# Dense token experts against routed token stages: route, experts on gathered rows, and a combine stage whose gathers add into the shared part

## The chip, the core and the metric

The kernel runs on one core of a Trainium2 chip. The core has five engines with queues of their own: TensorE (PE, matmuls and transposes, with PEld its weight loads), VectorE (DVE), ScalarE (ACT), GpSimd (POOL) and SyncE (SP). Transfers between the device's memory and the core's run on 16 DMA engines; SP, ACT and POOL issue them. The metric is the device time of the whole program in microseconds (us), the median of several runs. The profile is one execution, taken apart by the hardware profiler.

## The reference

The program is a small tower: a token stage that maps 3000 tokens of 640 inputs to 512, a linear attention layer, and a routed feed-forward layer. Only the first of the three is touched. Cut to it:

```python
nx = _ln(xk.reshape(-1, d * K), ln_pre_g, ln_pre_b)          # 3000 x 640
shared = _swiglu(nx, shared_w12, shared_w3)                  # 640 -> 2 x 128 -> 512
logits = nx @ router_w.T + router_b                          # 8 experts
probs = jax.nn.softmax(logits, -1)
w, idx = jax.lax.top_k(probs, TOPK)                          # TOPK = 2
w = w / (jnp.sum(w, -1, keepdims=True) + 1e-20)
combine = jnp.sum(jax.nn.one_hot(idx, E, dtype=nx.dtype) * w[..., None], axis=1)
hid = jnp.einsum('td,efd->tef', nx, experts_w12)
gate, val = jnp.split(hid, 2, axis=-1)
eo = jnp.einsum('teh,eoh->teo', jax.nn.silu(gate) * val, experts_w3)
routed = jnp.einsum('teo,te->to', eo, combine)
out = _ln(shared + routed, ln_post_g, ln_post_b)             # 3000 x 512
```

Written so, every token goes through all 8 experts and the result is weighted with zeros for 6 of them.

## The kernel before, in words

`build()` calls the stages one after the other; each opens its own semaphores and ends with a barrier of all engines: `moe_phase(..., "tok")` (tiles `tok_*`), `kv_phase` (`kv_*`), `query_phase` (`q_*`), `moe_phase(..., "ffn")` (`ffn_*`, `rt_*`), `expert_phase` (`ex_*`) and `combine_phase` (`cb_*`).

The token stage is dense, as the reference is written. Its 3000 tokens are 8 batches `b` of 3 tiles of 125 rows. For each batch the PE runs a fixed loop over 9 experts `c` (8 and the shared one, all of whose weights stay in the core once they are split): `gate_up` is 30 matmuls of 128x376 (two halves, 5 blocks of 128 inputs, three products of high and low parts each, lines 76 to 78 in the helper `three`), `down` is 9 matmuls of 125x512. Operands are split into a high part of type fp32r and the rest, the low part. ACT does silu and rounds to the high part, DVE multiplies and takes the low part, and DVE adds each expert's result into `tok_acc`, weighted by `tok_comb` (line 747), which is zero where the expert isn't chosen. Beside it, spread over the loop of the batch before by the function `at_time`, stand the transposes of the next batch (line 418), its layer norm (statistics line 602, normalise line 618), router and choice. SP loads x (lines 305, 321, 339) and weights (line 312); POOL stores the result `h` (line 393).

The routed feed-forward layer later in the program already has the form that the change gives the token stage. Its `moe_phase(..., "ffn")` stores the normalised rows (line 318) and loads the next ones behind them, POOL scatters the tokens' ids into a list by expert (line 387); `expert_phase` makes tables on DVE, loads ids (line 1630), gathers rows with an indirect DMA (line 1639) and runs units of rows through the weights of one expert, whose number SP reads with a value load (a register filled from a tile) ahead of line 1590; `combine_phase` gathers the two rows of each token (line 1887) and DVE adds them, weighted (line 1896).

## Time and profile before

| what | us |
|---|---|
| median of 3 runs (lowest, highest) | 2646.47 (2645.03, 2651.49) |
| span of the profiled execution, which is its own time | 2649.2 |
| token stage: span from the start to the first instruction of `kv_phase` | 636.81 |
| PE busy over the span | 2238.7 (85%) |
| DVE, ACT, POOL busy | 1548.3, 932.7, 254.4 |

A line of a window view gives, for a stretch of the span, the busy time of each engine with its number of instructions, the TensorE clock that was granted (1.00 is 2.4 GHz, 0.50 is 1.2 GHz; a value between is a mean), the busy share of the DMA engines and the rate. A line of the timeline gives the start, the duration, engine, line of the code, operation, result and operands with their shapes, the count of instructions that were put together, and in brackets how long the engine stood idle just before and what released it. SPq, ACTq and POOLq are the queues' own instructions, such as the issue of a DMA, which takes far less time than the transfer itself. Durations of matmuls overlap: their starts tell the pace.

### The profile page before, as it was taken

What the parts mean: (1) busy time and instruction counts of PE and PEld (TensorE: products, weight loads), DVE (VectorE), ACT (ScalarE), POOL (GpSimd) and SP (SyncE); (2) the same over time, 40 slices, a digit from 0 to 9 for tenths busy, and PEclk for the clock granted to TensorE, in tenths of its full rate; (3) what the DMA queues carried; (4) which work ended last, traced back from release to release, by engine and by line L of the source; (5) the groups of instructions that cost most, each with busy time, mean ns of one, the idle gap of its engine ahead of it and who ended that gap; (6) DMA issues with size and microseconds to landing.
All of it is one profiled execution on the core that took longest, in us unless ns stands there. A gap on an engine that the chain in (4) does not pass through costs nothing. (4 is left out here: it accounts for less than half of the span.)

```text
span 2649.2 us, 38045 instructions
## 1 busy us (share of the span) xinstructions
PE 2238.7 (85%) x13126; PEld 2020.8 (76%) x13126; DVE 1548.3 (58%) x3518; ACT 932.7 (35%) x1736; POOL 254.4 (10%) x311
## 2 busy tenths in 40 slices
PE   4999999992899599999999993766789499999950
PEld 3899989992687499999999992656678489999940
DVE  4666667663776465555555553545556566666634
ACT  3333323320443343333333331322223156666620
POOL 0000000000001000000000000111112122221135
PEclk9999999996899799999999997888899799999975
DMA  4200000002232421110111003211110167777736
GB/s 118 75 27 27 27 27 10 7 10 84 91 129 103 133 82 55 56 52 6 56 55 55 2 13 105 77 51 45 38 35 13 62 215 236 243 240 236 236 114 204
DMA packets 116578, 228.53 MB, mean 86 GB/s; under 512 B 23924, under 2 KB 40996, under 8 KB 116436
## 3 DMA queue, kind: packets, MB, share of 16 engines
q1 hardware_dynamic: 76580, 145.82, 16.6%
q0 software_dynamic: 32272, 58.49, 7.3%
q10 hardware_dynamic: 7584, 22.40, 2.5%
q8 instruction: 80, 1.31, 0.2%
q14 instruction: 62, 0.51, 0.1%
HBM read 168.99 MB, written 57.53 MB: 86 GB/s over the span
## 5 line engine op out<-in xcount | busy, mean ns | idle before, releaser
L76 PE MATMUL tok_gu<-tok_x_hi,tok_w_hi 128*128 128x376 f32 x720 | 243.7, 338 | 0.0
L78 PE MATMUL tok_gu<-tok_x_hi,tok_w_lo 128*128 128x376 f32 x720 | 240.0, 333 | 0.0
L77 PE MATMUL tok_gu<-tok_x_lo,tok_w_hi 128*128 128x376 f32 x720 | 239.6, 333 | 0.0
L76 PE MATMUL ex_gu<-ex_x_hi,ex_w_hi 128*128 128x256 f32 x744 | 210.8, 283 | 3.8 <-issue 3.8
L78 PE MATMUL ex_gu<-ex_x_hi,ex_w_lo 128*128 128x256 f32 x744 | 210.8, 283 | 0.0
L77 PE MATMUL ex_gu<-ex_x_lo,ex_w_hi 128*128 128x256 f32 x744 | 210.1, 282 | 0.0
L76 PE MATMUL q_qp<-q_x_hi,q_wq_hi 128*128 128x376 f32 x512 | 172.1, 336 | 36.5 <-DVE q_wq_lo L1432 34.8
L78 PE MATMUL q_qp<-q_x_hi,q_wq_lo 128*128 128x376 f32 x512 | 172.3, 337 | 0.0
L77 PE MATMUL q_qp<-q_x_lo,q_wq_hi 128*128 128x376 f32 x512 | 172.0, 336 | 0.0
L1410 ACT ACTIVATE q_rel<-q_qp,q_bias 128x376 f32<-128x376 f32 x128 | 73.6, 575 | 263.5 <-PE q_qp L78 263.5
L76 PE MATMUL q_wp<-q_wo_hi,q_a_hi 128*125 128x512 f32 x384 | 161.2, 420 | 0.1
L1444 DVE TENSOR_SCALAR q_ex<-q_qp,q_bias 128x376 f32<-128x376 f32 x128 | 77.8, 608 | 138.2 <-ACT q_rel L1410 137.7
L78 PE MATMUL q_wp<-q_wo_hi,q_a_lo 128*125 128x512 f32 x384 | 151.7, 395 | 0.0
L77 PE MATMUL q_wp<-q_wo_lo,q_a_hi 128*125 128x512 f32 x384 | 151.6, 395 | 0.0
L76 PE MATMUL ffn_gu<-ffn_x_hi,ffn_w_hi 128*128 128x376 f32 (+1 forms) x384 | 137.5, 358 | 4.1 <-DVE rt_next L704 4.1
L76 PEld LDWEIGHTS ex_gu<-ex_x_hi,ex_w_hi 128*128 128x128 f32 x744 | 135.4, 182 | 5.8 <-issue 4.4
L552 ACT ACTIVATE tok_sil<-tok_gu 128x375 f32<-128x375 f32 x72 | 34.8, 483 | 295.0 <-PE tok_gu L78 295.0
L76 PEld LDWEIGHTS tok_gu<-tok_x_hi,tok_w_hi 128*128 128x128 f32 x720 | 135.2, 188 | 1.7
L77 PEld LDWEIGHTS ex_gu<-ex_x_lo,ex_w_hi 128*128 128x128 f32 x744 | 135.5, 182 | 1.2
L77 PEld LDWEIGHTS tok_gu<-tok_x_lo,tok_w_hi 128*128 128x128 f32 x720 | 135.2, 188 | 0.9
L78 PEld LDWEIGHTS ex_gu<-ex_x_hi,ex_w_lo 128*128 128x128 f32 x744 | 135.5, 182 | 0.0
L78 PEld LDWEIGHTS tok_gu<-tok_x_hi,tok_w_lo 128*128 128x128 f32 x720 | 135.3, 188 | 0.0
(323 smaller groups left out, 6016.4 us busy)
## 6 DMA issues: line engine op xcount, KB each, us to landing
ex_w_raw<-ffn_w SPq DMA_DIRECT2D x31, 1408.0 KB
ex_w_raw<-ffn_w SPq DMA_DIRECT2D x31, 512.0 KB
y<-ex_y ACTq DMA_DIRECT2D x31, 512.0 KB, 3.1
tok_xn<-x SPq DMA_DIRECT2D x8, 937.5 KB
xT_hi<-kv_x_hi POOLq DMA_DIRECT2D x8, 752.0 KB
xT_lo<-kv_x_lo POOLq DMA_DIRECT2D x8, 752.0 KB
q_x_hi<-xT_hi SPq DMA_DIRECT2D x8, 752.0 KB
q_x_lo<-xT_lo SPq DMA_DIRECT2D x8, 752.0 KB
```

The costliest lines, as they stand in the source:

```text
L76: eng.matmul(out, w_hi, x_hi, start=first, stop=False)
L77: eng.matmul(out, w_hi, x_lo, start=False, stop=False)
L78: return eng.matmul(out, w_lo, x_hi, start=False, stop=last)
L552: a.activation(sil[0:h, npar, 0:N], gu[0:h, npar, 0, 0:N], ACT.Silu).then_inc(sil_done, 1)
L1410: nc.scalar.activation(rel[:, z, :], qp[:, z, 0:BN], ACT.Relu, bias=bias[:, h:h + 1]).then_inc(rel_done, 1)
L1444: nc.vector.tensor_scalar(ex[:, z, :], qp[:, z, 0:BN], bias[:, h:h + 1], 0.0, ALU.add, ALU.min).then_inc(mn_done, 1)
```

## The change

The call of `moe_phase(..., "tok")` is replaced by three stages; the code from `kv_phase` on is the same.

1. `tok_route_phase` (`tr_*`): layer norm, shared expert, router and choice of two experts for each token. SP loads x, stores the normalised rows to `tok_xn`, and loads the weights of all 9 experts, one per batch, which are split and kept (`tk_w1_hi` and so on). ACT copies the shared expert's result from PSUM into `tr_acc` and stores it to `tok_shared`. Softmax and choice run once for two batches (6 tiles). POOL scatters pairs (token, weight) into a list by expert, 12 indirect DMAs for two batches.
2. `tok_expert_phase` (`te_*`): 54 units of 128 rows in 27 pairs. For a pair SP loads 2 lists of ids, POOL gathers 2 x 128 rows of `tok_xn`, PE transposes them, runs `gate_up` (15 matmuls of 128x256 for each unit, rows as the stationary side, weights moving), turns the hidden part (2 transposes) and runs `down` (3 matmuls of 128x512 for each unit); the weights' address comes from a value load on PE for each unit. DVE weights the result on its way out of PSUM, and SP stores 512 KB to `tok_y`. All 54 units run, whatever the choice.
3. `tok_combine_phase` (`tc_*`): for each of 24 tiles, SP loads the shared part into a slot of `h` (6 slots, two batches), POOL gathers the row of the first expert with `compute_op=add` into the same slot, and, when that has landed, the row of the second. DVE takes the layer norm's statistics of batch b+1 and then finishes batch b; ACT stores a whole batch. The load of batch b+2 waits for the store of batch b.

The diff, cut to its core:

```diff
--- before.py
+++ after.py
+TU = 128
+TNU = (2 * T + E * (TU - 1)) // TU
+TMAXC = -(-T // TU)
+TREGION = TMAXC * TU
+TSLOTS = E * TREGION + TU
+K1 = 640
+KT1 = K1 // P
+PAIR = 2 * BT
...
+def tok_route_phase(nc, x_src, w1, w2, router, router_b, ln_g, ln_b, ident_dram, upper_dram, wts, routes, xn_d, ids_d,
+                    shared_d):
...
+            sp.dma_start(xn[:, 1], rows(x_src, 1)).then_inc(x_in[1], 16)
+            weights(1)
+            sp.wait_ge(xn_done, BT)
+            sp.dma_start(rows(xn_d, 0), xn[:, 0]).then_inc(xn_out[0], 16)
+            sp.wait_ge(xn_done, 2 * BT)
+            sp.dma_start(rows(xn_d, 1), xn[:, 1]).then_inc(xn_out[1], 16)
+            for b in range(B):
+                par = b % 2
+                if b + 2 < B:
+                    sp.wait_ge(tr_full, (b + 1) * KT1)
+                    sp.wait_ge(xn_out[par], 16 * (b // 2 + 1))
+                    sp.dma_start(xn[:, par], rows(x_src, b + 2)).then_inc(x_in[par], 16)
+                    sp.wait_ge(xn_done, (b + 3) * BT)
+                    sp.dma_start(rows(xn_d, b + 2), xn[:, par]).then_inc(xn_out[par], 16)
+                if b + 2 < E + 1:
+                    weights(b + 2)
...
+            for b in range(B):
+                nxt = b + 1 < B
+                if nxt:
+                    transposes(b + 1, 0)
+                    transposes(b + 1, 1)
+                if b % 2 == 0 and b:
+                    ranks(b // 2 - 1)
+                if b == 0:
+                    pe.wait_ge(wlo_done, 2)
+                shared_half(b, 0)
+                if nxt:
+                    transposes(b + 1, 2)
+                router_logits(b)
+                if nxt:
+                    transposes(b + 1, 3)
+                shared_half(b, 1)
+                if nxt:
+                    transposes(b + 1, 4)
+                token_logits(b)
+                down(b)
+            ranks(B // 2 - 1)
...
+            def keep(b):
+                if b:
+                    act.wait_ge(acc_out, 16 * b)
+                else:
+                    act.wait_ge(ids_zero, 16)
+                for t in range(BT):
+                    act.wait_ge(dn_full, b * BT + t + 1)
+                    a.activation(acc[:, t, :], dn[0:TP, t, :], ACT.Copy).then_inc(acc_done, 1)
+                act.wait_ge(acc_done, (b + 1) * BT)
+                act.dma_start(rows(shared_d, b), acc[:]).then_inc(acc_out, 16)
...
+                if b % 2:
+                    softmax(b // 2)
+                if b + 2 < B:
+                    statistics(b + 2)
+                if b % 2:
+                    choose(b // 2)
+                if b + 2 < B:
+                    normalise(b + 2)
+                split_w(b + 1)
+            find_slots(B // 2 - 1)
...
+def tok_expert_phase(nc, xn_d, ids_d, y_d, wts, routes, ln_g, ln_b, ident_dram):
...
+            def gate_up(i):
+                pe.wait_ge(xlo_done, i + 1)
+                if i >= 2:
+                    pe.wait_ge(hid_done, i - 1)
+                for j in range(2):
+                    e = pe.value_load(uexp_i[0:1, 2 * i + j:2 * i + j + 1], min_val=0, max_val=E - 1)
+                    out = gu[:, i % 2, j].rearrange("p h n -> p (h n)")
+                    for k in range(KT1):
+                        tk = slice(j * TU, (j + 1) * TU)
+                        hi = w1_hi[:, bass.ds(e, 1), k, :].squeeze(1)
+                        lo = w1_lo[:, bass.ds(e, 1), k, :].squeeze(1)
+                        mm = three(pe, out, x_hi[:, i % 2, k, tk], x_lo[:, i % 2, k, tk], hi, lo, k == 0, k == KT1 - 1)
+                mm.then_inc(gu_full, 1)
...
+            def down(i):
+                pe.wait_ge(hlo_done, i + 1)
+                for j in range(2):
+                    if i:
+                        pe.wait_ge(y_done, 2 * (i - 1) + j + 1)
+                    e = pe.value_load(uexp_i[0:1, 2 * i + j:2 * i + j + 1], min_val=0, max_val=E - 1)
+                    tk = slice(j * TU, (j + 1) * TU)
+                    three(pe, dn[:, j, :], h_hi[:, i % 2, tk], h_lo[:, i % 2, tk],
+                          w2_hi[:, bass.ds(e, 1), :].squeeze(1), w2_lo[:, bass.ds(e, 1), :].squeeze(1), True,
+                          True).then_inc(dn_full, 1)
+            pe.wait_ge(const_in, 48)
+            pe.wait_ge(table_done, 1)
+            transposes(0)
+            transposes(1)
+            for i in range(NS):
+                gate_up(i)
+                if i + 2 < NS:
+                    transposes(i + 2)
+                if i:
+                    down(i - 1)
+                turn(i)
+            down(NS - 1)
...
+def tok_combine_phase(nc, y_d, shared_d, post_g, post_b, routes, dst):
...
+            for i in range(NT):
+                if i >= 2 * BT and i % BT == 0:
+                    sp.wait_ge(stored, 16 * (i // BT - 1))
+                sp.dma_start(h[:, i % (2 * BT), :], shared_d[i * TP:(i + 1) * TP, :]).then_inc(b_in[i % (2 * BT)], 16)
+        @block.gpsimd
+        def _(pool):
+            for b in range(B):
+                for r in range(2):
+                    for t in range(BT):
+                        i, s = b * BT + t, (b % 2) * BT + t
+                        if r:
+                            pool.wait_ge(y_in[s], 16 * (2 * (b // 2) + 1))
+                        else:
+                            pool.wait_ge(b_in[s], 16 * (b // 2 + 1))
+                        pool.indirect_dma_start(h[:, s, :], None, y_d,
+                                                bass.IndirectOffsetOnAxis(ap=routes["row"][:, r, i:i + 1], axis=0),
+                                                compute_op=ALU.add).then_inc(y_in[s], 16)
+        @block.scalar
+        def _(act):
+            for b in range(B):
+                act.wait_ge(var_done, b + 1)
+                nc.scalar.activation(rs[:, b % 2], ve[:, b % 2], ACT.Sqrt).then_inc(sqrt_done, 1)
+                if b:
+                    act.wait_ge(out_done, b * BT)
+                    act.dma_start(dst[(b - 1) * BT * TP:b * BT * TP, :].rearrange("(t p) d -> p t d", p=TP),
+                                  h[:, ((b - 1) % 2) * BT:((b - 1) % 2 + 1) * BT, :]).then_inc(stored, 16)
+            act.wait_ge(out_done, B * BT)
+            act.dma_start(dst[(B - 1) * BT * TP:B * BT * TP, :].rearrange("(t p) d -> p t d", p=TP),
+                          h[:, BT:2 * BT, :]).then_inc(stored, 16)
...
+            combine(0)
+            dve.wait_ge(const_in, 32)
+            for b in range(B):
+                if b + 1 < B:
+                    combine(b + 1)
+                finish(b)
...
-              "tok")
+    tok_xn = scratch("tok_xn", (T, K1), F32)
+    tok_ids = scratch("tok_ids", (TSLOTS, 2), I32)
+    tok_shared = scratch("tok_shared", (T, D), F32)
+    tok_y = scratch("tok_y", (TNU * TU, D), F32)
+    with ExitStack() as ctx:
+        routes = {
+            "count": ctx.enter_context(nc.sbuf_tensor("tk_count", [TP, E], F32)),
+            "slot_f": ctx.enter_context(nc.sbuf_tensor("tk_slot_f", [TP, 2, NT], F32)),
+            "row": ctx.enter_context(nc.sbuf_tensor("tk_row", [TP, 2, NT], I32)),
+        }
+        with ExitStack() as held:
+            wts = (held.enter_context(nc.sbuf_tensor("tk_w1_hi", [P, E + 1, KT1, 256], F32R)),
+                   held.enter_context(nc.sbuf_tensor("tk_w1_lo", [P, E + 1, KT1, 256], F32R)),
+                   held.enter_context(nc.sbuf_tensor("tk_w2_hi", [P, E + 1, D], F32R)),
+                   held.enter_context(nc.sbuf_tensor("tk_w2_lo", [P, E + 1, D], F32R)))
+            tok_route_phase(nc, x, tok_w1, tok_w2, tok_router, tok_router_b, ln_pre_g, ln_pre_b, ident, upper, wts,
+                            routes, tok_xn, tok_ids, tok_shared)
+            tok_expert_phase(nc, tok_xn, tok_ids, tok_y, wts, routes, ln_pre_g, ln_pre_b, ident)
+        tok_combine_phase(nc, tok_y, tok_shared, ln_post_g, ln_post_b, routes, h1)
```

Three places in the order of the instructions, on the engines that wait or are waited for. On SP, in the middle of the token stage's start: before, loads of x (`tok_xn<-x`) and of weights (`tok_raw<-tok_w`), the later x loads all behind the weights.

```order
L305 DMA tok_xn<-x 125x3x640
L312 DMA tok_raw<-tok_w 128x5x128 x2
L312 DMA tok_raw<-tok_w 128x512 [waits tok_wlo_done]
L321 DMA tok_xn<-x 125x3x640
L312 DMA tok_raw<-tok_w 128x5x128 [waits tok_wlo_done] x2
L312 DMA tok_raw<-tok_w 128x512 [waits tok_wlo_done]
L339 DMA tok_xn<-x 125x3x640 [waits tok_tr_full]
```

Now, on the same engine (`tok_xn<-tr_xn` is the store of the normalised rows):

```order
L1006 DMA tok_xn<-tr_xn 125x3x640 [waits tr_xn_done]
L1012 DMA tr_xn<-x 125x3x640 [waits tr_xn_out0,tr_tr_full]
L1014 DMA tok_xn<-tr_xn 125x3x640 [waits tr_xn_done]
L992 DMA tr_raw<-tok_w 128x5x256 [waits tr_wlo_done]
L993 DMA tr_raw<-tok_w 128x512
L1012 DMA tr_xn<-x 125x3x640 [waits tr_xn_out1,tr_tr_full]
```

Each load of x now stands behind the store of the batch before it, which waits for that batch's normalisation. On PE, at a change of expert: before, `down` of one expert and `gate_up` of the next with nothing between them but a batch's transposes.

```order
L76 MATMUL tok_dn<-tok_w_hi,tok_h_hi 125x512
L77 MATMUL tok_dn<-tok_w_lo,tok_h_hi 125x512
L78 MATMUL tok_dn<-tok_w_hi,tok_h_lo 125x512
L418 MATMUL tok_tp<-tok_ident,tok_xn 128x125 x3
L76 MATMUL tok_gu<-tok_x_hi,tok_w_hi 128x376
L77 MATMUL tok_gu<-tok_x_lo,tok_w_hi 128x376
```

Now, in the expert stage, from one unit's `down` over the turn to the next pair (`te_dn`, `te_ht`, `te_gu`; TENSOR_LOAD is the value load of the expert's number, ISA and REGISTER_ALU work on registers):

```order
L1546 TENSOR_LOAD te_uexp_i
L1546 ISA x2
L76 ISA
L76 MATMUL te_dn<-tk_w_hi,te_h_hi 128x512
L77 REGISTER_ALU
L77 MATMUL te_dn<-tk_w_lo,te_h_hi 128x512
L78 MATMUL te_dn<-tk_w_hi,te_h_lo 128x512
L1538 MATMUL te_ht<-te_ident,te_hid 128x128 x2
L1524 TENSOR_LOAD te_uexp_i
L1524 ISA x2
L76 ISA
L76 MATMUL te_gu<-tk_w_hi,te_x_hi 128x256
```

Each unit has a value load ahead of `gate_up` and one ahead of `down`, and two register operations for each group of three matmuls.

## Rows read from the trace of the kernel before

**Rows 1.** Windows: busy us of each engine (instructions), clock, DMA share, GB/s

```profile
400.00:600.00 200.00, 199.68 (x1092) 184.75 (x1091) 131.44 (x311) 53.73 (x94) 3.89 (x3) 1.00 0.03 11
1620.00:2100.00 480.00, 359.95 (x1832) 308.63 (x1832) 262.67 (x747) 124.86 (x215) 59.98 (x56) 0.86 0.17 46
2142.00:2555.00 413.00, 408.33 (x2934) 384.07 (x2933) 257.78 (x441) 254.18 (x503) 73.53 (x107) 1.00 0.67 221
2555.00:2649.00 94.00, 0.00 (x0) 0.00 (x0) 35.98 (x48) 0.00 (x0) 61.12 (x48) 0.50 0.67 197
```

**Rows 2.** Timeline of SP's queue at 637 us

```profile
636.81 0.26 SPq L957 DMA_DIRECT2D kv_h_in<-h  x1
```

**Rows 3.** Timeline of PE, at full clock, of four shapes

```profile
302.03 0.33 PE L77 MATMUL tok_gu<-tok_x_lo,tok_w_hi 128*128 128x376 f32 x1
302.20 0.33 PE L78 MATMUL tok_gu<-tok_x_hi,tok_w_lo 128*128 128x376 f32 x1
...
307.18 0.40 PE L76 MATMUL tok_dn<-tok_w_hi,tok_h_hi 128*125 128x512 f32 x1
307.42 0.39 PE L77 MATMUL tok_dn<-tok_w_lo,tok_h_hi 128*125 128x512 f32 x1
...
2129.39 0.28 PE L77 MATMUL ex_gu<-ex_x_lo,ex_w_hi 128*128 128x256 f32 x1
2129.50 0.28 PE L78 MATMUL ex_gu<-ex_x_hi,ex_w_lo 128*128 128x256 f32 x1
...
2148.47 1.03 PE L1656 MATMUL ex_tp<-ex_ident,ex_xg 128*128 128x128 f32 x8
```

**Rows 4.** DMA view, 102 to 113 us (one load of x): rate in 40 slices

```profile
GB/s 0 0 0 0 104 104 365 352 112 65 84 112 112 140 121 121 130 140 140 102 140 190 140 121 121 130 140 140 112 130 130 140 130 112 140 121 65 0 0 0
```

**Rows 5.** Timeline of SP's queue and of DVE, ffn stage

```profile
1711.10 0.28 SPq L318 DMA_DIRECT2D xn<-ffn_xn  x1
1711.47 0.50 SPq L339 DMA_DIRECT2D ffn_xn<-h  x1
...
1731.16 1.29 DVE L602 BATCH_NORM_STATS2 ffn_st<-ffn_xn 125x6 f32<-125x512 f32 x2 [16.00 <-DMA ffn_xn<-h]
```

**Rows 6.** Timeline of DVE, first batch of the token stage

```profile
15.13 2.46 DVE L602 BATCH_NORM_STATS2 tok_st<-tok_xn 125x6 f32<-125x320 f32 x6 [13.96 <-DMA tok_xn<-x]
...
19.26 0.16 DVE L90 TENSOR_TENSOR tok_rs<-tok_rs,tok_tmp 125x3 f32<-125x3 f32 x1
19.46 1.66 DVE L618 TENSOR_SCALAR tok_xn<-tok_xn,tok_mv,tok_rs 125x640 f32<-125x640 f32 x3
```

**Rows 7.** DMA view, 60 to 600 us: issues, KB, us to landing

```profile
h<-tok_acc POOLq DMA_DIRECT2D x7, 750.0 KB, 9.6
...
tok_raw<-tok_w SPq DMA_DIRECT2D x5, 256.0 KB, 2.6
```

**Rows 8.** Timeline of POOL, SP's queue and PE, from ffn to expert stage

```profile
2089.87 1.18 POOL L387 DMA_INDIRECT ids<-ffn_tids,ffn_slots  x1 [0.30 <-issue]
...
2100.28 0.14 POOL L1615 IOTA ex_thr<- 125x12 f32 x1 [9.23 <-POOLq L71]
...
2108.33 0.35 SPq L1596 DMA_DIRECT2D ex_w_raw<-ffn_w  x1
2109.46 0.38 SPq L1590 DMA_DIRECT2D ex_w_raw<-ffn_w  x1
...
2124.79 0.55 PE L76 MATMUL ex_gu<-ex_x_hi,ex_w_hi 128*128 128x256 f32 x1 [1.46 <-issue]
```

**Rows 9.** Timeline of ACT's queue, POOL, DVE; last a group by line (mean ns)

```profile
2551.00 0.34 ACTq L1781 DMA_DIRECT2D y<-ex_y  x1
...
2555.50 1.22 POOL L1887 DMA_INDIRECT cb_y<-y,rt_row  x1 [50.58 <-PEq L1872]
...
2562.51 1.54 DVE L1896 SCALAR_TENSOR_TENSOR rt_base<-cb_y,rt_weight,rt_base 125x512 f32<-125x512 f32 x2 [18.67 <-DMA cb_y<-y,rt_row]
...
L1896 DVE SCALAR_TENSOR_TENSOR rt_base<-cb_y,rt_weight,rt_base 125x512 f32<-125x512 f32 x48 | 36.0, 751 | 64.4 <-DMA cb_y<-y,rt_row 63.6
```

More of the change, by code:

```diff
@@ new lines, in unit_tables @@
+def unit_tables(link, v, dve, count, thr, uiota, unit, maxc, nu, region, tiles, slot_f, row, table_done):
+    over, units, uinc, uge, uexp, ublk, shift, starts, in_region, rowf, uexp_i, ublk_i = tiles
+    link(v.tensor_tensor(over[:], count[:].unsqueeze(2).broadcast_to((TP, E, maxc)),
+                         thr[:].unsqueeze(1).broadcast_to((TP, E, maxc)), ALU.is_gt))
+    link(v.tensor_reduce(units[:], over[:], AX.X, ALU.add))
+    usrc, step, uz = units[:], 1, 0
+    while step < E:
+        link(v.tensor_copy(uinc[:, uz, 0:step], usrc[:, 0:step]))
+        link(v.tensor_tensor(uinc[:, uz, step:E], usrc[:, step:E], usrc[:, 0:E - step], ALU.add))
+        usrc, step, uz = uinc[:, uz], step * 2, 1 - uz
+    link(v.tensor_tensor(uge[:], usrc.unsqueeze(1).broadcast_to((TP, nu, E)),
+                         uiota[:].unsqueeze(2).broadcast_to((TP, nu, E)), ALU.is_le))
+    link(v.tensor_reduce(uexp[:], uge[:], AX.X, ALU.add))
+    link(v.scalar_tensor_tensor(out=ublk[:], in0=uexp[:], scalar=float(maxc), in1=uiota[:], op0=ALU.mult, op1=ALU.add))
+    link(v.tensor_tensor(uge[:], uge[:], units[:].unsqueeze(1).broadcast_to((TP, nu, E)), ALU.mult))
+    link(v.tensor_tensor(units[:], usrc, units[:], ALU.subtract))
+    link(v.tensor_scalar(uexp[:], uexp[:], float(E - 1), None, ALU.min))
+    v.tensor_copy(uexp_i[:], uexp[:]).then_inc(table_done, 1)
+    dve.wait_ge(table_done, 1)
+    link(v.tensor_reduce(uexp[:], uge[:], AX.X, ALU.add))
+    link(v.tensor_tensor(ublk[:], ublk[:], uexp[:], ALU.subtract))
+    link(v.tensor_scalar(ublk[:], ublk[:], float(E * maxc), None, ALU.min))
+    v.tensor_copy(ublk_i[:], ublk[:]).then_inc(table_done, 1)
+    link(v.scalar_tensor_tensor(out=shift[:], in0=units[:], scalar=-float(unit), in1=starts[:], op0=ALU.mult,
+                                op1=ALU.add))
+    link(v.tensor_tensor(in_region[:], starts[:].unsqueeze(1).broadcast_to((TP, 2 * NT, E)),
+                         slot_f.unsqueeze(2).broadcast_to((TP, 2 * NT, E)), ALU.is_le))
+    link(v.tensor_tensor(in_region[:, :, 1:E], in_region[:, :, 1:E],
+                         shift[:, 1:E].unsqueeze(1).broadcast_to((TP, 2 * NT, E - 1)), ALU.mult))
+    link(v.tensor_reduce(rowf[:], in_region[:, :, 1:E], AX.X, ALU.max))
+    link(v.tensor_tensor(rowf[:], slot_f, rowf[:], ALU.subtract))
+    link(v.tensor_copy(row, rowf[:]))
@@ L1921, in build @@
     kv_lo = scratch("kv_lo", (B, P, NKV, HD + 2), F32)
-    moe_phase(nc, x, lambda c, half: tok_w1[c][:, half * P:(half + 1) * P], lambda c: tok_w2[c],
-              [P] * tok_w1.shape[0], tok_router, tok_router_b, ln_pre_g, ln_pre_b, ln_post_g, ln_post_b, ident, h1,
-              "tok")
+    tok_xn = scratch("tok_xn", (T, K1), F32)
[17 more added lines that the diff above has]
+        tok_combine_phase(nc, tok_y, tok_shared, ln_post_g, ln_post_b, routes, h1)
     kv_phase(nc, h1, wk, wv, bk, bv, ident, xT_hi, xT_lo, kv_hi, kv_lo)
```

629 lines of the change are left out of this document (added).

## The prediction

> **What bounds the kernel now.** I read the windows of the trace first. From 400 to 600 us the TensorE (PE) is busy 199.68 of 200 us at clock 1.00 while the DVE has 131 us of work and the ACT 54 [rows 1]. So the dense token stage is the PE's; every other engine has room. It ends where the first instruction of the next stage, the first load of `kv_phase`, is issued: 636.8 us [rows 2]. Nothing behind that line changes, so the whole sum is what stands in place of these 636.8 us. Of the PE's timeline the starts matter, not the durations, since matmuls overlap: 0.17 us for 376 columns, 0.24 for 512, 0.12 for 256, some 0.11 for a transpose (eight take 1.03 with the tail of the last), at full clock [rows 3].
>
> The PE's own work falls by more than half. Dense: 8 batches x 9 experts x (30 x 0.17 + 9 x 0.235) = 520 us and some 34 of router and transposes. New: 8 x 11.4 (30 + 15 matmuls of 376 columns, 9 of 512, 15 transposes) = 91 us in the route stage, and 27 pairs of units x 6.3 (30 x 0.12, 6 x 0.235, 12 x 0.11) = 170 in the expert stage. If the PE still set the end, 290 us would go. The question is what is late instead, so each new stage is priced as a chain.
>
> **Route stage.** Its x and xn tiles are 125 rows of 640. Such a load moves at about 125 GB/s once it runs [rows 4], so 960 kB take 7.7 us and the 768 kB of a shared part 6.1. Before, 8 such loads hid under 600 us of matmuls. Now SP's queue holds, for each batch, the load of x, then the store of xn, then one expert's weights, and the store waits for the batch's normalisation. The next load is behind it both in SP's order and in its ring. The ffn stage has the same pair: store and load issued at 1711.10 and 1711.47, the statistics of the loaded tile at 1731.16, 20 us later, DVE waiting 16.0 of it [rows 5]. There the matmuls covered it; here the PE has only 11.4 us per batch (at half clock 23), so it doesn't.
> - One period: statistics to normalised 6.0 us (15.13 to 19.46 + 1.66) [rows 6]; issue 1.4; store 7.7; weights 2.6 [rows 7]; load 7.7: 25.4. The ACT's store of the shared part is on the same kind of transfer, 6.1 more; and on every second batch `choose` stands on DVE between statistics and normalisation, 24 small operations, 0.20 apart as those of [rows 6]: 4.9, in the mean 2.5. Sum 34.0.
> - Bounds: 25.4 if the shared store and `choose` fall into gaps; 42 by the 20 us of [rows 5] grown to 960 kB (25), with weights, statistics and shared store on top. I take 34.0, as each of its parts has a row, while in [rows 5] scatters and a third load share the time.
> - Start: normalised at 21.1 [rows 6], then two stores, a third load (3 x 7.7), two sets of weights and issues: third tile there at 50. Five periods, 170. Last normalisation with `choose` 13. Then two bodies of the PE, 23, softmax, choice and slots of the last pair (some 75 operations of 0.2) 15; 12 scatters at 1.18 + 0.30 [rows 8], 18; and from the last scatter to the next stage 9.2, as between ffn and expert stage (2091.05 to 2100.28) [rows 8]. Sum 298, bounds 255 to 338.
>
> **Expert stage.** The expert stage of the ffn shows its start: 24.5 us from its first instruction to the first gate matmul (2100.28 to 2124.79), with the same tables, ids load, gather, transposes [rows 8]. Then 27 pairs. All 54 units run, whatever the routes. The PE array needs 6.3 per pair; ACT, DVE and POOL (two gathers, 3.0) have less to do per pair, by the code's widths. New to the PE is a value load ahead of each unit, in gate and down, four per pair, whose result is the address of the next matmul. PE has none in the trace. SP has: one shows as the gap from 2108.68 (2108.33 + 0.35) to 2109.46, 0.78 us [rows 8]. Bounds per pair: 6.3 (hidden) and 6.3 + 4 x 0.78 = 9.4. I take three of four as exposed, 8.6, since one falls behind a wait for `hlo_done` anyway: 232. After the last pair silu, turn, down, eviction and store take some 5, and the step to the next stage 4.5 (2551.00 to 2555.50) [rows 9]: 9.5. Sum 266, bounds 204 to 288.
>
> What the Trainium skill would make of it: "TensorE: Matmul & The Clock Gate", section on architectural detail, gives the TensorE a queue 64 deep, against 8 on the others. If matmuls queued so far ahead cover the value loads, a pair is 6.3; no row here has a value load on PE. By that rule the stage takes 204, which is rival C below, worked out from the rows alone.
>
> **Combine stage.** Two batches of `h` tiles, and each step waits for the one before: load of the shared tile, gather r=0 into it, gather r=1 into it (only after r=0 has landed), statistics of batch b+1, and only then `finish(b)`, the store of b, which frees the tiles for the load of b+2.
> - Gathers: POOL needs 1.2 + 0.3 each; the first two of the last stage, 1.22 + 0.30 apart, are used 7.0 us after the first's start, 5.5 after the second's [rows 9]. Below, the 256 kB at 125 GB/s [rows 4] and 1.2 of descriptors make 3.3. I take 4.3. The third tile's load lands 4.2 after the first's, so 4.2 + 2 x 4.3 = 12.8.
> - Statistics of the last tile 0.65 [rows 5], three aggregates and one addition 0.20 apart [rows 6] 0.8: 1.6 with issues. `finish`: root and Newton, six steps of 0.20, 1.2, six operations of 0.75 [rows 9]: 5.6. Store of 768 kB: 9.6 issue to landing from POOL [rows 7], 6.1 + some 2 by [rows 4]; I take 8.4. Load of the first tile 2.1 + 1.7: 3.8. Period 32.2.
> - First two batches 30, six periods 193, last statistics 1.6, two `finish` and the last store 20.8, end of stage 2.6 (an estimate from the 4.5 above, of which the store is a part): 248. What an accumulating gather costs above a plain one no row shows. Below nothing is excluded, for it is the same transfer with a read more; above, I bound it by the same transfer once more, some 7 per period, +50. I take none, since descriptors and writes are the same. Bounds 190 (if loads and stores overlap with gathers) to 298.
>
> The additions that DVE would do after a plain gather (0.75 each [rows 9]) go, but DVE isn't the late one here. What the Trainium skill would make of the gather: "DMA: Bandwidth & Descriptors", section on the anatomy of one DMA, fits 2.0 us + bytes/436e3, for 256 kB 2.6 us. The trace disagrees (5.5 at the stage's start); by it the period would lose 3.4 and the stage 24.
>
> **Sum.** 298 + 266 + 248 = 812 in place of 636.8: +175. On the profiled execution's 2649.2 that is 2824; the median is 2.7 under that execution, so 2822.
>
> **Rivals.**
> - A, faster: everything overlaps, and the stages run at the floors of their transfers and of the PE. Route 15 + 8 x 24.1 (7.7 + 7.7 + 6.1 + 2.6) + 39 + 18 + 9 = 274; expert 204; combine as the 94 us of the last stage (48 gathers, 24 stores, transfers all along) [rows 1] and 24 loads of 2.1: 144. Sum 622, 15 under 637: 2632. It decides for faster as soon as the three stages together stay under 629. For it: PE work falls by 290. Against: each load waits for a store in the code, with two buffers. 0.04.
> - B: only the combine overlaps (gathers of one batch beside the store of the other): 144 for 248, 2719. Against: `combine(b+1)` ahead of `finish(b)` on DVE. 0.08.
> - C: the value loads cost nothing, 6.3 per pair: 2822 - 62 = 2760. 0.14.
> - D: the expert stage at the lower clock. From 2142 on, 99% busy, the clock is 1.00; in the ffn stage, 75% busy, it is 0.86 [rows 1]. A PE at 6.3 of 8.6 is between. At 0.86 it costs 1.0 per pair, 28, inside the range; at 1.2 GHz throughout, 13.5 per pair: 2955. 0.09.
> - E: an accumulating gather costs twice a plain one: 2872. 0.15.
> - That the change doesn't do what it says can't hide here: the matmuls are counted above with all 54 units; only the accumulation (E) could be something else than a gather.
>
> **How the numbers follow.** Forecast (serial chains) 0.47, E 0.15, C 0.14, D 0.09, B 0.08, A 0.04; 0.03 is left for a mixture that ends near no change. The range 2715 to 2905 holds the forecast with its bounds, E, C and B; it leaves out D, A and the last, 0.16. A measurement tells 0.3% (8 us) from no change: faster 0.04, within 0.03, slower 0.93.
>
> **What would show it.** In the profile after: the PE's busy share falls in the first stages while the end moves out; `tr_st` statistics wait for the DMA of `tr_xn`, some 15 to 19 us per batch, and successive x loads are 30 to 37 us apart; successive `te_` gate groups 8 to 9.5 us apart, at clock near 1.00; in the combine, successive stores of `h` 28 to 36 us apart and POOL and DVE idle for most of it. Wrong if x loads follow each other at 25 us or less, pairs at 6.3, or stores of `h` at 20.

## The result and the profile after

| | median us | span of the profiled execution |
|---|---|---|
| before | 2646.68 | 2649.2 |
| after | 3110.15 (3108.76 to 3113.42) | 3107.7 |

The ratio is 1.1748, with a 95% interval of 1.1731 to 1.1765: 463 us slower. The forecast was 2822 (2715 to 2905). Its sign was right, its size was not: it expected a loss of 175 us and the loss is 2.6 times as large.

The page of the kernel after, busy time over the span and the granted clock in 40 slices of 78 us:

```profile
PE 2025.1 (65%) x11944; PEld 1814.8 (58%) x11944; DVE 1428.3 (46%) x3209; ACT 975.6 (31%) x1817; POOL 451.5 (15%) x490
...
PEclk9666677777555579989999999978898988999985
```

The PE's busy time fell (2238.7 to 2025.1 us), by 214 us where the forecast had 290. The first 14 slices, 1091 us, are the three token stages, and there the PE is idle for two thirds of the time (357 us busy, where 261 were counted at full clock), at a clock that is mostly between 0.5 and 0.7 and 0.66 in the mean. Where each stage begins is seen in SP's queue, whose first instruction in each is a load (start, duration, in us):

```profile
316.54 0.34 SPq L1461 DMA_DIRECT2D te_ident<-ident  x1
...
744.33 0.34 SPq L1670 DMA_DIRECT2D tc_post<-ln_post_g  x1
...
1091.36 0.28 SPq L1840 DMA_DIRECT2D kv_h_in<-h  x1
```

| stage | forecast | after | difference |
|---|---|---|---|
| route | 298 | 316.5 | +18 |
| expert | 266 | 427.8 | +162 |
| combine | 248 | 347.0 | +99 |
| sum, in place of 636.8 [rows 2] | 812 | 1091.4 | +279 |

1091.4 - 636.8 = 454.6, of the 458.5 by which the two profiled executions differ; the other 4 lie in the last stage of the program, whose code is the same (from its first gather to the end 97.7 us, before 93.7). So the miss has two places, the expert stage and the combine stage.

**The expert stage** takes 16.1 us for a pair of units, from one store of results to the next ((724.92 - 355.21) / 23 over the stage), and the forecast was 8.6. One turn, from the timeline of all engines:

```profile
484.58 0.38 SPq L1477 DMA_DIRECT2D tok_y<-te_y  x1
...
485.74 1.70 SPq L1471 DMA_DIRECT2D te_idw<-tok_ids  x2
...
488.93 0.18 POOL L1500 TENSOR_TENSOR te_fence<-te_fence 1x1 f32<-1x1 f32 x1 [13.25 <-issue]
489.58 0.95 POOL L1502 DMA_INDIRECT te_xg<-tok_xn,te_idw  x1 [0.46 <-issue]
490.84 0.95 POOL L1502 DMA_INDIRECT te_xg<-tok_xn,te_idw  x1 [0.30 <-issue]
...
494.59 2.40 PE L1516 MATMUL te_tp<-te_ident,te_xg 128*128 128x128 f32 x10 [6.57 <-DMA te_xg<-tok_xn,te_idw]
...
496.64 0.78 PE L76 MATMUL te_dn<-tk_w_hi,te_h_hi 128*128 x1
...
498.38 1.45 DVE L1621 TENSOR_SCALAR te_y<-te_dn,te_idw 128x512 f32<-128x512 f32 x2 [9.48 <-PE te_dn L78]
...
499.85 0.38 SPq L1477 DMA_DIRECT2D tok_y<-te_y  x1
```

Read from the top, each line begins where the one before lands. Results of a pair are out, SP stores them; 1.16 us later, after the store's issue (0.38) and a value load, it issues the loads of two lists of ids, for the pair four further on; when the second has landed, POOL gathers twice (13.25 us idle before; the profile names no releaser, in the code it is the wait for the lists); when the rows are there PE transposes (6.57 us idle before, on that gather); only behind these transposes stand `down`'s matmuls in PE's order, and then the next result is out, 15.3 us after the last. It is a closed loop through SP, two DMAs, POOL, PE and DVE, and PE, the busiest engine, works for only 56% of the time (the windows below).

**The combine stage** takes 45 us per batch, from one store of `h` to the next, where 32.2 was forecast. The same view, around the gathers of one batch:

```profile
896.03 0.27 ACTq L1698 DMA_DIRECT2D h<-tc_h  x1
...
903.69 1.02 SPq L1675 DMA_DIRECT2D tc_h<-tok_shared  x3
...
908.32 1.99 POOL L1687 DMA_INDIRECT tc_h<-tok_y,tk_row  x1 [27.05 <-DMA tc_h<-tok_shared]
910.62 2.01 POOL L1687 DMA_INDIRECT tc_h<-tok_y,tk_row  x1 [0.30 <-issue]
912.93 2.00 POOL L1687 DMA_INDIRECT tc_h<-tok_y,tk_row  x1 [0.30 <-issue]
917.28 1.99 POOL L1687 DMA_INDIRECT tc_h<-tok_y,tk_row  x1 [2.34 <-DMA tc_h<-tok_y,tk_row]
920.99 1.99 POOL L1687 DMA_INDIRECT tc_h<-tok_y,tk_row  x1 [1.72 <-DMA tc_h<-tok_y,tk_row]
924.83 1.99 POOL L1687 DMA_INDIRECT tc_h<-tok_y,tk_row  x1 [1.85 <-DMA tc_h<-tok_y,tk_row]
926.43 0.69 DVE L1714 BATCH_NORM_STATS2 tc_st<-tc_h 125x6 f32<-125x512 f32 x1 [30.44 <-DMA tc_h<-tok_y,tk_row]
...
933.90 0.69 DVE L1714 BATCH_NORM_STATS2 tc_st<-tc_h 125x6 f32<-125x512 f32 x1 [2.91 <-DMA tc_h<-tok_y,tk_row]
...
940.83 0.27 ACTq L1698 DMA_DIRECT2D h<-tc_h  x1
```

The store at 896.03 lets the load go at 903.69, 7.7 us later; its first tile is there 4.6 us later. These are what the forecast had (8.4 and 3.8). But a gather of the first expert's rows, issued at 908.32, has landed at 917.28, when POOL goes on with the second one into the same tile, and this one is used at 926.43: 9.0 and 9.1 us where 4.3 was forecast, and POOL itself needs 1.99 where a plain gather took 1.22 [rows 9]. From the first gather to the start of the last tile's statistics it is 25.6 us (908.32 to 933.90), where 12.8 were forecast: the two gathers, 9.0 and 9.1, and 7.6 by which the third tile's second gather starts behind the first tile's, where 4.2 was taken for the third tile's load. The other links of the period together are as forecast, so these 12.8 us more are what makes 45 of 32.2.

### The profile page after: what moved, and what is told of

Same layout as the page of the kernel before. It is cut to its first block and busy times, and to the rows that moved or that the text cites. A ratio compares the mean times of both kernels' runs of the same rounds, so it can differ in the third digit from the quotient of the medians.

```text
span 3107.7 us, 36378 instructions
## 1 busy us (share of the span) xinstructions
PE 2025.1 (65%) x11944; PEld 1814.8 (58%) x11944; DVE 1428.3 (46%) x3209; ACT 975.6 (31%) x1817; POOL 451.5 (15%) x490
## 3 DMA queue, kind: packets, MB, share of 16 engines
q0 software_dynamic: 52896, 82.18, 10.7%
## 5 line engine op out<-in xcount | busy, mean ns | idle before, releaser
L1884 PE MATMUL kv_tp<-kv_ident,kv_xn 125*128 125x125 f32 x96 | 14.7, 293 | 374.4 <-DMA kv_bias<-bv 372.1
L1884 PEld LDWEIGHTS kv_tp<-kv_ident,kv_xn 125*128 125x128 f32 x96 | 11.5, 150 | 379.4 <-DMA kv_bias<-bv 372.5
L1516 PE MATMUL te_tp<-te_ident,te_xg 128*128 128x128 f32 x270 | 62.2, 414 | 214.5 <-DMA te_xg<-tok_xn,te_idw 214.5
L1516 PEld LDWEIGHTS te_tp<-te_ident,te_xg 128*128 128x128 f32 x270 | 52.0, 218 | 219.7 <-DMA te_xg<-tok_xn,te_idw 177.0
L1621 DVE TENSOR_SCALAR te_y<-te_dn,te_idw 128x512 f32<-128x512 f32 x54 | 39.8, 750 | 247.0 <-PE te_dn L78 246.7
L1714 DVE BATCH_NORM_STATS2 tc_st<-tc_h 125x6 f32<-125x512 f32 x24 | 16.7, 694 | 275.3 <-DMA tc_h<-tok_y,tk_row 275.3
L1574 ACT ACTIVATE te_xf<-te_tp,te_gb 128x256 f32<-128x256 f32 x135 | 64.5, 564 | 239.0 <-PE te_tp L1516 188.8
```

The source lines that it names most:

```text
L1516: mm = pe.transpose(tp[:, g, c:c + TU], xg[:, i % XR, j, k * P:(k + 1) * P], ident[:])
L1574: a.activation(xf[:, i % 2, k, :], tp[:, k // 2, (k % 2) * 256:(k % 2) * 256 + 256], ACT.Identity, bias=gb[:, 1, k:k + 1], scale=gb[:, 0, ...
L1621: v.tensor_scalar(y[:, i % 2, j, :], dn[:, j, :], idw[:, i % IR, j, 1:2].bitcast(F32), None, ALU.mult).then_inc(y_done, 1)
L1714: v.bn_stats(st[:, t, :], h[:, s, :]).then_inc(stats, 1)
L1884: mm = pe.transpose(tp[:, k % 2, i * TP:(i + 1) * TP], xn[:, par, i, k * P:(k + 1) * P], ident[0:TP, 0:TP])
```

## The experiments

All are edits of the kernel after, one thing at a time at first. Times are medians; the kernel before was run beside them (2650 to 2651 us).

**A longer ring of id lists.** The lists lie in a ring, places that are used in turn and used again. Only its length changes:

```diff
-    XR, IR = 3, 4
+    XR, IR = 3, 8
```

> One change in the expert stage: the ring of id lists has 8 places and not 4 (the time after is 3110 us, the profiled execution 3107.7, a pair of units takes 16.1 us). Theory (ring): the list of pair i+4 is loaded only when the result of pair i is out, its gather waits for it, its transposes stand on PE ahead of down(i+1), so list, gather, transposes and down form a loop of 15 to 16 us. With 8 places the loop spans four pairs more; a pair falls to what PE needs, 6.3 to 9.4 us, and the time to 2885 to 2965. Rival (value loads or the lower clock hold PE): a pair stays at 14 to 16 us and the time above 3060.

Measured: 2888.5 us, 222 less than after. The expert stage takes 208.2 us (317.86 to 526.03) and not 427.8. PE's timeline, the first `down` of two successive pairs:

```profile
432.94 0.48 PE L76 MATMUL te_dn<-tk_w_hi,te_h_hi 128*128 x1
...
439.46 0.47 PE L76 MATMUL te_dn<-tk_w_hi,te_h_hi 128*128 x1
```

A pair takes 6.5 us, and the forecast had 6.3 for the array alone. And the stretch of 100 us in the middle of the stage, in the windows of both kernels (busy us of PE, PEld, DVE, ACT, POOL with their instructions, then the clock, DMA share and GB/s); first after:

```profile
400.00:500.00 100.00, 55.96 (x304) 50.55 (x303) 24.38 (x33) 27.38 (x52) 12.53 (x18) 0.71 0.23 72
```

and with the longer ring:

```profile
400.00:500.00 100.00, 99.98 (x739) 91.88 (x738) 56.40 (x78) 65.83 (x127) 29.34 (x42) 1.00 0.61 173
```

PE goes from 56% busy at clock 0.71 to always busy at clock 1.00. So both the stall and the low clock came from the loop: with four places the list of pair i+4 waits for the result of pair i, and the transposes that need it stand ahead of `down` of pair i+1. With eight places the loop spans five pairs in place of one, and from 345 to 520 us POOL waits for a list only once, for 0.2 us.

**No value loads.** The ring of eight, and PE takes the weights of expert 0 throughout:

```diff
-                    e = pe.value_load(uexp_i[0:1, 2 * i + j:2 * i + j + 1], min_val=0, max_val=E - 1)
+                    e = 0
```

> The ring of 8 id lists, and PE takes expert 0's weights for every unit: no value load and no register address in the expert stage (it leaves out the choice of the expert). Compared with the ring of 8 alone (2888 us). Theory (PE's queue covers the value loads, a pair is the array's 6.3 to 6.5 us with or without them): 2878 to 2890. Rival (three of four value loads exposed, 2.3 us a pair, as predicted): 2820 to 2835.

Measured: 2877.8 us, 10.7 less than with the ring alone. The stage shrinks from 208.2 to 196.1, and the middle stretch holds 772 matmuls where it held 739:

```profile
400.00:500.00 100.00, 100.00 (x772) 95.04 (x771) 58.63 (x81) 67.30 (x128) 27.19 (x39) 1.00 0.61 177
```

That is 0.28 us a pair (6.5 x 33 / 772) for four value loads and some 24 register operations, and a few us more at the stage's start. Hidden, as the theory said, but not wholly: it lies at the lower edge of what was expected, and far from the 2.3 us a pair of the forecast. The Trainium skill, "TensorE: Matmul & The Clock Gate", section on architectural detail, gives TensorE's queue 64 places. The trace agrees in so far as 0.28 us of four loads are left, where one took 0.78 on SP [rows 8]; how far ahead the matmuls were queued no run here shows.

**Plain gathers, same waits.** The addition is left out of both gathers, nothing else:

```diff
-                                                bass.IndirectOffsetOnAxis(ap=routes["row"][:, r, i:i + 1], axis=0),
-                                                compute_op=ALU.add).then_inc(y_in[s], 16)
+                                                bass.IndirectOffsetOnAxis(ap=routes["row"][:, r, i:i + 1], axis=0)).then_inc(y_in[s], 16)
```

> In the combine stage both gathers are plain, without the addition (it leaves out the sums: the second row overwrites the first and the shared part); every wait is the same. Theory (an accumulating gather is dear): a gather lands in 4 to 5.5 us and not 9.1, POOL's part is 1.2 and not 2.0, the period of a batch falls from 44.4 us to 33 to 36, the time by 65 to 90 us, to 3020 to 3045. Rival (the transfers wait for one another on the same DMA engines, whatever the gather does): a gather still takes 8 us or more and the time moves by less than 25.

Measured: 3038.9 us, 71 less. The combine stage takes 267.5 us and not 347, a batch 34.7; the two other stages, with the same code, took 5 us more each in this execution, so the stage's own 80 is the better number. The timeline of POOL and DVE for one batch:

```profile
880.04 1.19 POOL L1687 DMA_INDIRECT tc_h<-tok_y,tk_row  x1 [23.23 <-DMA tc_h<-tok_shared]
882.12 1.20 POOL L1687 DMA_INDIRECT tc_h<-tok_y,tk_row  x1 [0.88 <-DMA tc_h<-tok_shared]
...
885.88 1.20 POOL L1687 DMA_INDIRECT tc_h<-tok_y,tk_row  x1 [0.41 <-DMA tc_h<-tok_y,tk_row]
...
891.63 0.69 DVE L1713 BATCH_NORM_STATS2 tc_st<-tc_h 125x6 f32<-125x512 f32 x1 [23.93 <-DMA tc_h<-tok_y,tk_row]
```

5.8 us from the first gather to the second into the same tile, 5.75 from that to its use (a little above the 4 to 5.5 expected), and 1.2 us of POOL. The DMA view of the two combine stages shows what differs (packets, MB, share of 16 engines); first after, from 745 to 1088 us:

```profile
q0 software_dynamic: 19968, 12.40, 27.1%
```

and with plain gathers, from 755 to 1018 us:

```profile
q0 software_dynamic: 10752, 12.34, 17.2%
```

The same 12.4 MB in 48 gathers, but 416 packets for an accumulating gather and 224 for a plain one. In time of DMA engines (share x 16 x stretch / 48) it is 31 us against 15. The theory holds: the waits and the neighbours were the same, so the price is the operation's.

**Finish before the next statistics.** DVE finishes batch b as soon as its statistics are there, ACT stores it at once; the gathers still accumulate:

```diff
-            combine(0)
             dve.wait_ge(const_in, 32)
             for b in range(B):
-                if b + 1 < B:
-                    combine(b + 1)
+                combine(b)
                 finish(b)
```

> In the combine stage DVE finishes batch b ahead of the statistics of batch b+1, and ACT stores it at once; accumulating gathers stay. Theory (the order makes the chain): the store of b and the load of b+2 run beside the gathers of b+1, and the period falls from 44.4 us to 24 to 30, the time by 100 to 150 us, to 2960 to 3010. Rival (the gathers are the bound, and slow down beside the store): the period stays above 38, the time falls by less than 50.

Measured: 3027.0 us, 83 less, between the two. The combine takes 260.7 us, 29.6 from store to store in the mean ((999.77 - 792.57) / 7). The DMA view of the stage from 760 to 980 us (issues, median us from issue to landing):

```profile
tc_h<-tok_y,tk_row POOLq DMA_INDIRECT x46, 11.3
```

where after has, from 760 to 1090 us:

```profile
tc_h<-tok_y,tk_row POOLq DMA_INDIRECT x46, 10.2
```

The order did make the chain: 29.6 is inside the theory's 24 to 30, though the stores come 20 to 25 and 37 to 40 us apart in turn. The rival has a part: the gathers land later still, 11.3 us against 10.2, with more transfers beside them (that it is the store was not tried by itself). That the gain stays under 100 has a plainer reason as well: the changed kernel has only six of its periods of 45 us, for its last two stores are 5.4 us apart, and this order has seven of 29.6.

**Gathers into tiles of their own, DVE adds.** Both gathers of a tile are plain, neither waits for the shared part or the other; DVE adds them to it:

```diff
+                    for r in range(2):
+                        v.tensor_tensor(h[:, s, :], h[:, s, :], ys[:, r, s, :], ALU.add).then_inc(added, 1)
+                        dve.wait_ge(added, 2 * (b * BT + t) + r + 1)
                     v.bn_stats(st[:, t, :], h[:, s, :]).then_inc(stats, 1)
...
-                                                compute_op=ALU.add).then_inc(y_in[s], 16)
+            for i in range(NT):
+                s = i % (2 * BT)
+                if i >= 2 * BT:
+                    pool.wait_ge(added, 2 * (i - 2 * BT + 1))
+                for r in range(2):
+                    pool.indirect_dma_start(ys[:, r, s, :], None, y_d,
```

> In the combine stage alone the two gathers of a tile are plain, go into tiles of their own without waiting for the shared part or for each other, and DVE adds both to the shared part (two additions of some 0.7 us a tile); the order of DVE and ACT and the two batches stay as in the changed kernel (3110 us). Theory (two dear gathers one after the other are most of the period): the period is finish 5.5, store 7.7, load 4.6, additions and statistics 6 to 8, 24 to 27 us and not 44.4, the time falls by 130 to 165 us, to 2945 to 2980. Rival (DVE's additions and the gathers' contention with the store give back what is won): the period stays above 34, the time above 3025, no better than plain gathers into the shared tile gave (3039).

Measured: 2978.8 us, 131 less; the combine takes 209.1 us. The timeline of one batch:

```profile
862.66 0.27 ACTq L1697 DMA_DIRECT2D h<-tc_h  x1
870.96 25.85 SPq L1677 DMA_DIRECT2D tc_h<-tok_shared  x6
875.26 1.42 DVE L1715 TENSOR_TENSOR tc_h<-tc_h,tc_ys 125x512 f32<-125x512 f32 x2 [12.62 <-DMA tc_h<-tok_shared]
...
888.13 0.27 ACTq L1697 DMA_DIRECT2D h<-tc_h  x1
```

Store, load 8.3 us later, the additions 4.3 us after that and waiting for the shared part (`tok_shared`), not for a gather; the next store 25.5 us after the last. The gathers have gone off the chain, and the 1.42 us that DVE adds per tile cost far less than the wait they replace.

**The load of x ahead of the store.** In the route stage SP issues the load of batch b+2 ahead of the store of batch b+1:

```diff
-            sp.wait_ge(xn_done, 2 * BT)
-            sp.dma_start(rows(xn_d, 1), xn[:, 1]).then_inc(xn_out[1], 16)
...
-                    sp.wait_ge(xn_done, (b + 3) * BT)
-                    sp.dma_start(rows(xn_d, b + 2), xn[:, par]).then_inc(xn_out[par], 16)
+                if b + 1 < B:
+                    sp.wait_ge(xn_done, (b + 2) * BT)
+                    sp.dma_start(rows(xn_d, b + 1), xn[:, 1 - par]).then_inc(xn_out[1 - par], 16)
```

> In the route stage SP issues the load of x for batch b+2 ahead of the store of batch b+1's normalised rows and not behind it (same two buffers). Theory (the load behind the store sets the period): successive loads come 26 to 30 us apart and not 37.4, the time falls by 40 to 60 us, to 3050 to 3070. Rival (load, store, weights and shared store fill the five DMA engines of these transfers anyway, or DVE and PE of a batch are as long): loads 34 us or more apart, the time falls by less than 20.

Measured: 3062.8 us, 47 less; the route takes 268.0 us and not 316.5. SP's queue, the first and the last of six loads of x that waited for a buffer:

```profile
36.06 0.29 SPq L1010 DMA_DIRECT2D tr_xn<-x  x1
...
173.82 0.28 SPq L1010 DMA_DIRECT2D tr_xn<-x  x1
```

and after:

```profile
35.85 0.27 SPq L1012 DMA_DIRECT2D tr_xn<-x  x1
...
179.09 1.19 SPq L1012 DMA_DIRECT2D tr_xn<-x  x1
...
210.95 0.27 SPq L1014 DMA_DIRECT2D tok_xn<-tr_xn  x1
...
222.99 1.34 SPq L1012 DMA_DIRECT2D tr_xn<-x  x1
```

27.6 us from load to load, where after has 37.4: the load stood behind the store, as forecast.

**Transfers in two parts.** Each direct transfer of 125 rows in the route and the combine stage is issued as one of 112 and one of 13 rows, by a helper in place of `dma_start`:

```diff
+        def parts(eng, to, src, done):
+            for a, z in ((0, 112), (112, TP)):
+                eng.dma_start(to[a:z], src[a:z]).then_inc(done, 16)
```

> In the route and the combine stage every direct transfer of 125 rows (x, normalised rows, shared part, result) is issued as two, of 112 and of 13 rows; order, buffers and gathers as in the changed kernel (3110 us). Theory (a transfer of 125 rows runs on five DMA engines, one of 112 rows on sixteen): a load of x takes 3 to 4 us and not 8, the route's period falls from 37.4 us to 24 to 29, the combine's store and load from 7.7 and 4.6 to some 4 each, its period from 44.4 to 37 to 40; the time falls by 80 to 130 us, to 2980 to 3030. Rival (the rate of these transfers is set elsewhere, and the split only adds issues): the time moves by less than 30 us.

Measured: 3008.5 us, 102 less; the route takes 247.5 us (the loads of x are 25.0 apart) and the combine 317.0 (stores 40.3 apart, just above the 37 to 40 expected). The chain of one batch in the combine (store, load, first gather):

```profile
862.30 0.82 ACTq L1672 DMA_DIRECT2D h<-tc_h  x2
866.61 2.40 SPq L1672 DMA_DIRECT2D tc_h<-tok_shared  x6
869.92 1.99 POOL L1695 DMA_INDIRECT tc_h<-tok_y,tk_row  x1 [21.59 <-DMA tc_h<-tok_shared]
```

4.3 us from store to load and 3.3 to the first gather, where after has 7.7 and 4.6. The DMA view around one store of `h` gives the busy share of the 16 DMA engines, in tenths, in 40 slices; first after, from 896 to 904 us:

```profile
DMA  0000323233233333333333332323232323230000
```

and in two parts, from 862 to 867 us:

```profile
DMA  0000000006999999899989997989632000000000
```

So the rate of 125 GB/s [rows 4], which the forecast took for the rate of such a transfer, is the rate of its shape: five of 16 engines are 0.31, and the share is 0.2 to 0.3; in two parts nearly all of them work (0.8 to 0.9 and more). The Trainium skill has the rule: in "DMA: Bandwidth & Descriptors", section on why a DMA increments its semaphore by 16, a transfer from SP or ACT runs on as many engines as the largest number up to 16 that divides the slowest dimension of both its sides, which here is the rows, so 5 for 125, 16 for 112 and 13 for 13. The trace agrees for 125 and 112, by the shares above.

**Everything at once.** The ring of 8, the load ahead of the store, two parts, tiles of their own, finish ahead of the next statistics, and four batches of buffers in the combine:

> Everything at once: ring of 8 id lists, x loads ahead of the store, transfers in 112 and 13 rows, plain gathers into tiles of their own with additions on DVE, finish and store of a batch ahead of the next batch's statistics, and four batches of buffers in the combine. Theory (the chains made the loss, the work is less than the dense stage's): route 200 to 230 us, expert 208, combine 130 to 165 in place of 316, 428 and 347; the time 2560 to 2625, faster than the kernel before. Rival (once the chains are cut the transfers are the bound, as they were in the forecast's floors): route 265, combine above 190, the time 2670 or more, slower than before.

Measured: 2593.7 us, ratio to the kernel before 0.9781 (0.9764 to 0.9798): faster than both. Its stages, from SP's queue:

```profile
237.22 0.34 SPq L1464 DMA_DIRECT2D te_ident<-ident  x1
...
446.06 0.34 SPq L1679 DMA_DIRECT2D tc_post<-ln_post_g  x1
...
579.17 0.28 SPq L1844 DMA_DIRECT2D kv_h_in<-h  x1
```

237.2, 208.8 and 133.1, together 579.2 in place of 636.8. The route is the one that came out above its 200 to 230. Its loads of x are now 23.0 us apart, but from the issue of the last one to the stage's end it is 101 us, in the kernel after 94: that end of the stage (the last batches, their choice and scatters) no edit shortened. In the combine stage the DMA engines are busy for 81% of the time (446 to 579 us), where after has 37%, so there little is left to be gained by waiting less.

**Everything, but the gathers accumulate.** As the run before, with the changed kernel's two gathers into the shared tile:

```diff
+                        if r:
+                            pool.wait_ge(y_in[s], 16 * (2 * (b // 4) + 1))
+                        else:
+                            pool.wait_ge(b_in[s], 32 * (b // 4 + 1))
...
+                                                compute_op=ALU.add).then_inc(y_in[s], 16)
```

> As the run with everything at once (2594 us), but with the changed kernel's accumulating gathers into the shared tile, the second waiting for the first; transfers in two parts, four batches of buffers, order of DVE and ACT as there. Theory (an accumulating gather keeps its price with the chains cut: POOL 2.3 us for each of 48 and 9 to 11 us from start to landing, twice per batch one after the other): the combine takes 155 to 200 us and not 133, the time 2612 to 2660, level with the kernel before or slower. Rival (with buffers ahead the gathers of other batches cover the wait, and the additions saved on DVE pay): the combine within 10 us of 133, the time 2585 to 2605.

Measured: 2661.6 us, ratio to the kernel before 1.0035 (1.0020 to 1.0049): the whole gain is gone. The combine takes 204.3 us and not 133.1, a little above the 155 to 200 expected. The waits of that stage (engine, line, what it waited for: us in total, times, longest):

```profile
DVE tc_st L1717 <- DMA tc_h<-tok_y,tk_row: 133.0, 23, 35.4
POOL tc_h L1694 <- DMA tc_h<-tok_y,tk_row: 64.8, 14, 10.8
```

With four batches of buffers POOL still waits 64.8 us for first gathers to land before it may issue the second ones, and DVE 133 us of the 198 (447 to 645 us) for their sums. The run brings back two things together, the operation and the order that it asks for (the first gather behind the shared part, the second behind the first); it does not say what each costs.

## Why the prediction was right and where it was wrong

- **What bounds the kernel before, and that the PE's savings don't set the end:** right. PE's busy time fell, by 214 us and not by 290, at the lower clock of these stages, and the end moved out.
- **Route stage, 298:** 316.5. The chain is the one told (DVE waits 14 to 15 us for each load; the run with the early load shortens it by 10 us a period). The term of 34.0 per period measured 37.4: five periods give the 17 of the 18. One of its parts was misread: the 2.6 for the weights is the row of one load of 256 KB [rows 7], and a batch here loads 640 and 256 KB, the larger of which took 13.5 us to landing in the median (60 to 250 us). From a store's issue to the next statistics it is 28.2 to 30.1 us, where the parts give 25.5. (The bound of 42 adds up to 39.7 by the parts that it names.) The two places where the sum rested on single rows, the start of the expert stage (24.5, measured 340.95 - 316.54 = 24.4) and the tail of the route (252.1, the last normalised rows, to 316.5: 64, forecast 65), held; the tail by some luck, as its parts measured 39.8, 20.0 and 4.7 for 38, 18 and 9.2.
- **Expert stage, 266:** the step that failed is the choice of what a pair waits for. The sum weighed PE's matmuls against its value loads and stopped there: "ACT, DVE and POOL (two gathers, 3.0) have less to do per pair". None of them was the bound. The wait chain through the ring of four id lists was not followed, though the code has it: `load_ids(i + IR)` after the result of pair i, and the transposes of pair i+2 ahead of `down(i-1)`. The trace before has the like of its links (a value load of 0.78 [rows 8]; from 2100 to 2555 us a list's load of 2.8 us to landing and a gather of 3.7), so it could have been priced; the turn above, in the trace after, adds it up to 15.3 us. The ring of 8 shows that this is the whole of it: a pair falls to 6.5.
- **Value loads, three of four exposed, 2.3 us a pair:** wrong, 0.28. Rival C (hidden) was right in the mechanism; its price was covered by the loop, so that it could not show in the result. The clock of 0.71 in the stage (rival D) was a consequence of the loop, as it went to 1.00 when the ring was longer. Two steps of rival D don't follow from its rows: 6.3 of 8.6 is 73%, below the 75% of the ffn stage and not between, and the 13.5 a pair has no parts named (twice 6.3 is 12.6).
- **Combine stage, 248:** the chain was right link by link, and the order of DVE and the store are in it as told. The term that was mis-sized is the gather: 4.3 us taken, 9.0 measured. The reason given for no more, that descriptors and writes are the same, does not hold: 416 packets against 224. Rival E (an accumulating gather costs twice a plain one) is what happened in kind, at 1.6 times by the wait (9.0 against 5.75), and its price was +50 for the stage; the run with plain gathers shows 80. Of the 99 the rest, 19, is for the most part the plain gather itself, which measured 5.75, taken at 4.3 although the row said 5.5.
- **Rival A** (floors, 622 for the three stages) was a kernel that could be built from this one: 579, once the chains were cut. It missed that the transfers' own rate was a matter of their shape.
- **The range:** it is narrower than the bounds of its terms added, which give 649 to 924 for the three stages and 2659 to 2934 for the median. Even those would have failed: the loop of the expert stage had no bounds (427.8 measured, 288 the upper one), and the combine stage, 347.0, went past its 298. The time ended 205 us outside the range.

## What to carry to other kernels

For each ring of buffers, write down the whole loop that refills one place (who frees it, who loads it, who uses it, and what stands ahead of that use in its engine's order) and divide its length by the places that are really ahead: here four places were one ahead, and a loop of 16 us became the period of work that takes 6.5. An addition in a gather is not free because an engine is spared: price the DMA that does it, with its order to the other one, against an addition on an engine that has room. A stage that is split in three pays for its chains three times, so the parts off the busiest engine have to be made deep (buffers, issue order, shape of the transfers) before the work saved is worth anything.

## What was not expected of the hardware

- An indirect gather of 125 rows of 2 KB with an addition: 416 packets and some 31 us of DMA engine time, against 224 and 15 for a plain one; 9.0 against 5.75 us from issue to use; POOL 1.99 against 1.19 us.
- Four value loads and 24 register operations on PE, between matmuls that read addresses from them: 0.28 us of a pair's 6.5.
- The 125-row transfers as 112 + 13 rows: 0.8 to 0.9 and more of the 16 DMA engines busy during a store and not 0.2 to 0.3, and 102 us of a kernel, by nothing but the split.
